# The 128 value products of a tile in two halves, with the query and key projections between them

### Which function is being tuned?

```python
q, k, v = x @ Wq + bq, y @ Wk + bk, y @ Wv + bv     # y = ctx[:, :32] (xattn0) or x (attn0)
q, k = rope(q), rope(k)
scores = einsum('bhqd,bhkd->bhqk', q, k) / 4        # + causal mask
attn = softmax(scores)                              # rows sum to one
out = einsum('bhqk,bhkd->bhqd', attn, v) @ Wo + bo
```

### What was edited?

PE's 128 value products of tile s-3 (as the profile counts them) are written as two loops of 64: heads 0 to 7 where all of them stood, and heads 8 to 15 after the bias of the query and key projections (L267) and ahead of the value projection (L276). The same instructions run; `pv_done` is counted up after the second half. On DVE the reciprocal of the sums (L397) moves from ahead of L401 to just ahead of the block transpose L441.

```diff
                     pe.wait_ge(sm["v_ready"], t + 1)
                     if t > 0:
                         pe.wait_ge(sm["o_ready"], t)
-                    for h in range(H):
+                    for h in range(H // 2):
                         for b in range(BT):
-                            mm = nc.tensor.matmul(psum[strip(b), O, h * DO:(h + 1) * DO], sm_pT[strip(b), u, h * S:(h + 1) * S],
-                                                  sm_v[strip(b), u, h, :], start=True, stop=True, skip_group_check=True)
-                    mm.then_inc(sm["pv_done"], 1)
+                            nc.tensor.matmul(psum[strip(b), O, h * DO:(h + 1) * DO], sm_pT[strip(b), u, h * S:(h + 1) * S],
+                                             sm_v[strip(b), u, h, :], start=True, stop=True, skip_group_check=True)
...
                     nc.tensor.matmul(psum[:, QK + t % 2, :], bias_pick[:], c.b_parts[:], start=False, stop=True,
                                      skip_group_check=True).then_inc(sm["qk_done"], 1)
+                if live(3):
+                    t, u = n(3)
+                    for h in range(H // 2, H):
+                        for b in range(BT):
+                            mm = nc.tensor.matmul(psum[strip(b), O, h * DO:(h + 1) * DO], sm_pT[strip(b), u, h * S:(h + 1) * S],
+                                                  sm_v[strip(b), u, h, :], start=True, stop=True, skip_group_check=True)
+                    mm.then_inc(sm["pv_done"], 1)
...
-                if live(3):
-                    t, u = n(3)
-                    dve.wait_ge(sm["pv_done"], t + 1)
-                    nc.vector.reciprocal(sm_rinv[:, u, :], psum[:, O, DH:H * DO:DO]).then_inc(sm["rinv_ready"], 1)
...
                     if t == 0:
                         bias(smalls[0])
+                if live(3):
+                    t, u = n(3)
+                    dve.wait_ge(sm["pv_done"], t + 1)
+                    nc.vector.reciprocal(sm_rinv[:, u, :], psum[:, O, DH:H * DO:DO]).then_inc(sm["rinv_ready"], 1)
                 if live(2):
                     t, u = n(2)
                     dve.wait_ge(sm["exp_ready"], t + 1)
```

### What did one profiled run look like?

The page is one execution under the profiler, slowest core; times in us unless marked ns, Lnnn a source line. Parts: engine busy times, 40 slices in busy tenths (PEclk is TensorE's granted clock), DMA queues, the critical chain, the costliest instruction groups (busy, mean ns, idle before and its releaser), DMA issues.

```text
span 998.0 us, 39451 instructions
## 1 busy us (share of the span) xinstructions
PE 906.3 (91%) x16050; PEld 741.3 (74%) x16050; DVE 680.4 (68%) x1765; ACT 465.8 (47%) x1197; POOL 381.5 (38%) x602
## 2 busy tenths in 40 slices
PE   4999889989746889999999999999977898999998
PEld 3777777777523678888888888888745568999976
DVE  5888798878775466666666666667568486555536
ACT  1222223322464645555555555556454434555541
POOL 6222223322396162333332242224047305766640
PEclk9999999999767999999999999999879799999999
DMA  7001400000001011111111111110037101222216
GB/s 254 25 19 56 155 4 4 5 4 4 3 1 48 3 50 51 51 50 54 62 66 65 52 50 51 50 50 3 2 132 307 43 0 59 81 75 77 79 65 237
DMA packets 29904, 60.96 MB, mean 61 GB/s; under 512 B 6000, under 2 KB 22480, under 8 KB 26416
## 3 DMA queue, kind: packets, MB, share of 16 engines
q1 hardware_dynamic: 25136, 48.00, 13.6%
q0 software_dynamic: 3744, 10.23, 3.0%
q10 hardware_dynamic: 864, 0.36, 0.2%
HBM read 49.27 MB, written 9.31 MB: 59 GB/s over the span
## 4 chain that ended last, share of the span: by engine, by line
PE 74%; issue 8%; DVE 7%; ACT 4%; POOL 4%; DMA 1%; DVEq 0%; ACTq 0%; POOLq 0%
PE psum L827 18%; PE psum L1605 7%; PE psum L903 7%; PE psum L261 6%; PE psum L234 4%; PE psum L890 3%; PE psum L1468 3%; PE psum L300 3%; PE psum L291 3%; PE psum L918 3%; PE psum L276 3%; ACT x_p L987 2%; PE psum L742 2%; PE psum L869 2%; PE psum L1488 1%
## 5 line engine op out<-in xcount | busy, mean ns | idle before, releaser
L987 ACT ACTIVATE x_p<-x_s,x_nmax 128x257 f32<-128x257 f32 x256 | 127.4, 500 | 100.0 <-DVE x_nmax L1020 99.9
L1051 DVE COPY x_pT<-psum 128x512 f32<-128x512 f32 x128 | 88.2, 689 | 56.3 <-PE psum L903 54.5
L1020 DVE CUSTOM_DVE_ANT_0 x_s<-psum,x_mask 128x257 f32<-128x257 f32 x256 | 94.3, 423 | 41.8 <-PE psum L890 41.1
L1076 POOL TENSOR_TENSOR x_ctx1l<-x_ctx,x_ctx1h 128x2064 fp32r<-128x2064 f32 x8 | 36.8, 4599 | 145.6 <-ACT x_ctx1h L770 145.6
L903 PE MATMUL psum<-ident,x_p 128*128 128x128 f32 x512 | 80.6, 280 | 5.6 <-ACT x_p L987 1.8
L1076 POOL TENSOR_TENSOR x_ctx0l<-x_ctx,x_ctx0h 128x2064 fp32r<-128x2064 f32 x7 | 32.2, 4599 | 104.1 <-ACT x_ctx0h L770 104.1
L903 PEld LDWEIGHTS psum<-ident,x_p 128*128 128x128 f32 x512 | 58.3, 141 | 17.1 <-ACT x_p L987 15.5
L918 PEld LDWEIGHTS psum<-x_v,x_pT 128*32 128x32 f32 x4096 | 48.3, 113 | 30.1 <-DVE x_pT L1051 18.2
L1708 POOL DMA_INDIRECT moe_outs<-me_out,me_goal x39 | 55.1, 1414 | 40.1 <-DVE me_out L1677 40.1
L1005 DVE TENSOR_SCALAR x_k<-psum,x_bk 128x258 f32<-128x258 f32 x128 | 57.7, 481 | 16.1 <-PE psum L827 16.1
L918 PE MATMUL psum<-x_v,x_pT 128*32 128x16 f32 x4096 | 61.0, 186 | 0.0
(11 more groups left out here) (293 smaller groups left out, 2744.3 us busy)
## 6 DMA issues: line engine op xcount, KB each, us to landing
x_ctx<-in_ctx SPq DMA_DIRECT2D x16, 1032.0 KB, 4.8
me_w<-in_moe_w SPq DMA_DIRECT2D x8, 1024.0 KB, 11.7
me_got<-moe_outs SPq DMA_DIRECT2D x8, 512.0 KB, 7.5
x_mask<-in_mask SPq DMA_DIRECT2D x16, 128.5 KB, 3.8
x<-in_x SPq DMA_DIRECT2D x4, 512.0 KB, 8.0
sm_cT<-in_ctx SPq DMA_DIRECT2D x16, 128.0 KB, 2.2
moe_rows<-me_xw SPq DMA_DIRECT2D x4, 512.0 KB, 4.9
me_ws<-in_moe_ws SPq DMA_DIRECT2D x1, 1024.0 KB, 4.8
```

The costliest lines, as they stand in the source:

```text
L987: nc.scalar.activation(x1_p[:, n, :], x1_s[:, rg, :], ACT.Exp, bias=x1_nmax[:, par, n:n + 1], scale=-1.0, accum_out=x1_sum[:, par, n:n + 1 ...
L1020: nc.vector.tensor_tensor_reduce(out=x1_s[:, rg, :], in0=psum[:, 2 + rg, 0:SK], in1=x1_mask[par][:, b, :], scale=1.0, scalar=-2 * MASKED, ...
L1051: nc.vector.tensor_copy(x1_pT[:, c].rearrange("p r k s -> p (r k s)"), psum[:, 6, :]).then_inc(x1["pT_ready"], 1)
L1076: eng.tensor_tensor(low[:], x1_ctx[:], high[:].bitcast(F32), ALU.subtract).then_inc(x1["ctx_split"], 1)
```

### What were the times without the change?

| what | value |
|---|---|
| median of 3 runs | 1004.77 us (1001.87 to 1009.84) |
| profiled execution, its own time | 999.8 us |
| its span, first to last instruction | 998.0 us |
| mean granted TensorE clock | 0.959 of full speed |
| PE busy | 906.3 us, 91% |
| DVE busy | 680.4 us, 68% |
| ACT busy | 465.8 us, 47% |
| POOL busy | 381.5 us, 38% |

### Did it help?

New time over old: 0.9923, so faster.

| | before | changed |
|---|---|---|
| median of 20 runs each | 1003.34 us | 994.76 us |
| profiled execution, own time | 999.8 us | 995.07 us |
| its span | 998.0 us | 993.3 us |
| mean granted TensorE clock | 0.959 | 0.957 |

The ratio is 0.9923, with a 95% interval of 0.9901 to 0.9946: 7.7 us faster (5.4 to 9.9). The two medians lie 8.6 us apart. One changed run of 1051.55 us was disturbed and is not in the ratio. The prediction was 1000.2 us in its sum (992 to 1010), 4.6 us faster.

The account below looks back on a forecast made before the run. The prediction took PE, busy 91% of the span, as the bound. Terms of -14.2 (breaks and clock), +9.9 (changes of shape) and -0.3 (step 16) sum to -4.6 us, from 1004.77 to 1000.2 us; range 992 to 1010.

Parts of the forecast that it names:

- What the breaks are: PE, mostly at L234: waits for the next 256-instruction code packet; 12.1 us in 26 steps, 12.6 us removed in all.
- quickest 128 pairs: PE from L291 through L300 and L224 into the first half: 2.85 us, against 3.3 us for a fetch.
- The price of a change of shape: PE, at entry, exit, head and tail of the extra burst: 0.34 us a step, 9.9 us over 29 steps.
- The waits that come nearer: L247, L261 and L267 start 0.5 us earlier; margins of 0.36 and 0.46 us remain, so cost nothing.
- the reciprocal: DVE's L397 moves onto the way from L267 to L370, where slack grows: costs nothing, and L397 never waits.
- The breaks that stay: PE waits for code left after the change: 0.5 us in all.
- The bound of 4 us: Upper bound on PE's remaining waits for code: 20 of the packet boundaries times 0.2 us.
- rival B: PE: fetch rate makes packets late wherever small matmuls lie, so halving only costs; 1014.7 us, 1009 with half regained; chance 0.12.
- The clock: PE, step from 97.95 to 108.81: without the 2.33 us break the clock need not fall there, 1.6 us gained.
- the long break: PE's 2.33 us stop just behind a burst, in L261, after which the clock fell; expected to go.
- The wait at step 16: PE waits 1.9 us for L370 on DVE; it would arrive 0.34 us later and wait less: -0.3 us.

Follow-up runs that it names:

- fifteen-and-one kernel: Changed kernel, but heads 0 to 14 stay in the first burst and only one head goes behind the projections: 1006.49 us, ratio 1.0028 to the kernel before.
- three parts: Changed kernel with heads in parts of 6, 5 and 5, the third ahead of the causal mask: 999.55 us, ratio 0.9945 to the kernel before.
- balanced kernel: Against the kernel before: output projection moved behind L224, projections split, value products as heads 0 to 9 and 10 to 15: 990.65 us, ratio 0.9873.
- halves alone: Changed kernel with the reciprocal put back ahead of the query sum: 1043.3 us, ratio 1.0393 to the kernel before.

### Why was the prediction right, and where it was not?

**What the breaks are: right.** Code arrives in packets of 256 instructions, and the long burst of small pairs outruns it. The distances of 256 instructions and the packets that land 1.2 to 1.6 us before each break ends show it, in all six traces of the two kernels. The fifteen-and-one kernel shows that the burst's length is what brings the breaks (same order, long burst, no gain). The prediction left one gap: its quickest 128 pairs, 2.85 us, were under its 3.3 us for a fetch. Such a block is there in the changed kernel, from 159.36 to 162.19 us (2.83 us), and PE doesn't stop behind it. Its packet started 0.12 us ahead of the boundary at 159.36, where PE was in the slow L297, as the prediction had guessed. Ahead of the break at 190.76 the packet started 0.6 us behind the boundary. The Trainium skill's sentence (Runtime: NRT & Kernel Launch, Instruction fetch mechanics) that a crossing is mostly hidden fits the changed kernel, 2.1 us in 220, and not the one before, 10.3 us.

**The price of a change of shape: right.** 0.34 us a step was the sum of starts in the earlier trace rows; 7.21 - 6.88 = 0.33 is measured. Entry 0.31, exit 0.97 against 0.86, as laid out.

**The waits that come nearer, and the reciprocal: right.** PE doesn't wait for x_updated or L331 in any clean step, and DVE's idle time has gone to L383 alone, as forecast, though it is 0.65 us there and not 0.8 (below). DVE never waits at L441 from 140 to 245 us.

**The breaks that stay: off.** 0.5 us was taken; 2.0 to 2.3 are there in each of three traces, all between 96 and 114 us, where DMA is busy. The prediction had counted the breaks by the length of the steps, and so counted these cost 2.8 us in the first trace: its two steps from L224 at 97.15 to L224 at 114.34 take 17.19 us in place of 2 x 7.21. The bound of 4 us held. They stand in the halves and at L297, the old L291, which the prediction had named as the sign of rival B: a small piece of its mechanism is there. The prediction's price for half of it, 1009 us, was a slip too: 1004.8 + 9.9 - 7.1 is 1007.6.

**The clock: wrong in its sum.** The 1.6 us did go where the long break was. But in all three traces of the changed kernel the clock fell in step 16 instead, and cost 1.7 us. In the kernel before it did so in one trace of three, and there it had fallen at the long break too. With three parts it did not fall in step 16, though PE waited 1.7 us there. So it isn't shown that taking one stretch at the lower level away brings the other; but the term should have had a bound of zero.

**The wait at step 16: off.** -0.3 us was claimed; PE waited 1.9 us there, as before. The step ahead of it had a break in the kernel before (0.65 us, ending at 125.45) and has none now. So PE comes to the wait about 0.5 us sooner and not 0.34 later. DVE, which had waited 0.31 us for that burst, is about 0.4 sooner too.

**The size.** For the 26 steps the terms were -12.1 + 0.5 - 1.6 - 0.3 + 26 x 0.34 = -4.7 us; the profiled pair shows -0.4 us and the means of three traces -2.5. The three errors above, 1.7 for the clock, 2.8 - 0.5 = 2.3 for the breaks and 0.3 for the wait, add up to 4.3 us, which is what the pair is off by. That the whole span of that pair still fell by 4.7 us is partly chance, from the stretches behind. The timed runs gave more, 7.7 us: the one execution that I read the breaks from was among the better ones of the kernel before (its 999.8 us is 3.5 under the median), while the first one of the changed kernel lies at its median. I had carried the difference over to the median unchanged, though the breaks that the change removes are among what varies between executions. So the mechanism and the price of the change are borne out, while the closeness of the total in the first pair is luck, and some 3 of the 7.7 us are not located.

### What carries over to other kernels?

Where a queue is unrolled and "issue" stands in the chain, count instructions between the breaks: if they are 256 apart, or a multiple, the engine outruns its code. Then spread small instructions among long ones, and go by how many fall into the time of a fetch (3.3 us by the prediction's estimate) and not by the longest run alone. Look for places next to other small instructions, since each further burst between full-size matmuls cost 0.23 to 0.33 us here; the balanced kernel kept more breaks than the changed one and still was no slower. When work is moved later, move its consumer on the other engine with it: without that, the same halves made the kernel 4% slower than before.

### What did the runs show of the hardware?

DVE's L434, a sum of two SBUF tiles of 128x256, can take longer when POOL adds in SBUF at the same time. In the changed kernel's step both run together:

```profile
187.66 0.73 POOL L498 TENSOR_TENSOR x<-x,attn_b_o 128x256 f32<-128x256 f32 x1 [4.00 <-ACT sm_xn L324]
187.73 0.94 DVE L434 TENSOR_TENSOR sm_k<-sm_cosd,sm_sind 128x256 f32<-128x256 f32 x1
```

It took 0.94 us there and 0.43 in step 16, with POOL idle. Its mean rose from 502 to 906 ns between 140 and 240 us, as the two came to overlap in nearly every step. That is more than DVE's missing 0.15 us of slack; with PE as the bound it cost nothing. Over the traces of four kernels (before, changed, halves alone, balanced) none of the 122 such sums of queries or keys between 30 and 250 us that had no POOL instruction beside them took over 0.43 us. With one beside it for over 0.3 us they took 0.36 to 0.95 us, so an overlap does not always cost. That POOL is the cause is read from these overlaps alone; no run took POOL's operation away.
